# Edge matrices picked by 32-row fp32 one-hot products from masked tiles, instead of 114-row fp32r products scaled on VectorE

### What is the reference?

```python
h = jnp.einsum('bnm,bmf->bnf', a, x @ W) + b            # layer 0, then norm over nodes, silu, + x
...
ei = jnp.broadcast_to(slots[:, :, None, :], (b, n, n, d))
ej = jnp.broadcast_to(slots[:, None, :, :], (b, n, n, d))
edge_feat = jnp.concatenate([ei, ej], axis=-1)
edge_out = _mlp(edge_feat, We1, be1, ge, bge, We2, be2)  # @We1, layernorm, *ge + bge, gelu, @We2
w = adjacency * (1.0 - jnp.eye(n))
messages = jnp.einsum('bij,bijd->bid', w, edge_out)
delta = _mlp(jnp.concatenate([slots, messages], axis=-1), Wn1, bn1, gn, bgn, Wn2, bn2)
return slots + delta
```

### Which lines change?

The edge stage is rebuilt. A unit is now 128 edges (8 nodes i by 16 columns j) times 4 column tiles J times 4 graphs, 2,048 columns of hidden values; there are 256. The 64 values of r of a row i are stored to memory and read back on 24 partitions per graph. VectorE multiplies them by a fixed one-hot mask, so that the picking matrix itself carries r (25 rows used of 32: 8 for i, 16 for j, 1 for the bias), and writes the result into a ring `cuts` in tile order, 128 neighbouring columns per tile. TensorE multiplies each 32-row tile with 128 columns of node rows, in fp32, each graph in its own 32 rows of the array and its own PSUM bank. ScalarE applies gelu straight from PSUM, in two instructions (512 and 1,536 columns). The weighing keeps its form. GpSimd builds the weight blocks by a product with a mask. The node products and their store move to stage 2; the turning of the sums moves to stage 4 (`gsA` to `gsT`). In stage 2 the variance is laid out i by j, the square roots go in batches, GpSimd adds x. In stage 1 the second adjacency load has rows of 2 KB instead of 128 B. The loops of the edge stage are written out.

```diff
-                for j in range(CT):
-                    t = t0 + j
-                    tb = t // (T // TB)
-                    ins = pe.matmul(hbuf[c % 2][:, GB * D * j:GB * D * j + GB * D], pick[jh][0:R_END, P * t:P * t + P],
-                                    nodes[jh][0:R_END, GB * D * tb:GB * D * tb + GB * D], start=True, stop=True)
-                ins.then_inc(h_ready, 1)
+                def gather(u):
+                    h, i = u // HU, u % HU
+                    s = h % SLOTS
+                    if i == 0:
+                        pe.wait_ge(row_in[s], ROW_LOADS * (h // SLOTS + 1))
+                    pe.wait_ge(pk_ready, u + 1)
+                    if u >= 1:
+                        pe.wait_ge(g0_ready, u)
+                    if u >= 2:
+                        pe.wait_ge(g_ready, u - 1)
+                    picked = cuts[:, IW * N * i:IW * N * (i + 1)].rearrange("p (J e) -> p J e", J=NJ)
+                    for J in range(NJ):
+                        for a in range(GB):
+                            q = slice(32 * a, 32 * a + 32)
+                            last = pe.matmul(gather_bank(u, a)[:, D * J:D * J + D], picked[q, J],
+                                             row[s][q, D * (NJ * i + J):D * (NJ * i + J) + D], start=True, stop=True)
+                    last.then_inc(h_ready, 1)
...
+                for u in range(NU + LAG):
+                    if u < NU:
+                        gather(u)
+                    if u >= LAG:
+                        weigh(u - LAG)
...
+                    act.activation(z[u % ZR][:, 0:CH], gather_bank(u, 0)[:], ACT.Gelu).then_inc(g0_ready, 1)
+                    b0 = 512 * (3 * (u % 2) + 1)
+                    act.activation(z[u % ZR][:, CH:UW], psum[:, b0:b0 + UW - CH], ACT.Gelu).then_inc(g_ready, 1)
...
-                        v.tensor_tensor(z[c % RING].rearrange("p (t g f) -> p t g f", g=GB, f=D),
-                                        hbuf[c % 2].rearrange("p (t g f) -> p t g f", g=GB, f=D),
-                                        r.unsqueeze(3).broadcast_to([P, CT, GB, D]), ALU.mult).then_inc(z_ready, 1)
+                        v.tensor_tensor(cuts[:, IW * N * i:IW * N * (i + 1)].rearrange("p (J e) -> p J e", J=NJ),
+                                        pick[s][:, IW * N * i:IW * N * (i + 1)].rearrange("p (e J) -> p J e", J=NJ),
+                                        cst[:, C_PICK:C_ROW].rearrange("p (e J) -> p J e", J=NJ), ALU.mult).then_inc(pk_ready, 1)
...
+                    for a in range(GB):
+                        b = GB * g + a
+                        sp.dma_start(pick[s][32 * a:32 * a + K_ONE, :],
+                                     r_d[b, IW * I0:IW * (I0 + HU)].rearrange("i j -> (i j)").partition_broadcast(K_ONE)).then_inc(pk_in[s], 16)
+                    for a in range(GB):
+                        b = GB * g + a
+                        for J in range(NJ):
+                            sp.dma_start(row[s][32 * a + K_A:32 * a + K_B, :].rearrange("p (I J f) -> p I J f", J=NJ, f=D)[:, :, J],
+                                         x_d[0, b, IW * I0:IW * (I0 + HU)].rearrange("(I p) f -> p I f", p=IW)).then_inc(row_in[s], 16)
+                        sp.dma_start(row[s][32 * a + K_B:32 * a + K_ONE, :].rearrange("p (I n) -> p I n", n=NJ * D),
+                                     x_d[1, b].rearrange("(p J) f -> p (J f)", J=NJ).unsqueeze(1).broadcast_to([JW, HU, NJ * D])
+                                     ).then_inc(row_in[s], 16)
...
-                pe.matmul(o, hT[:, at], wt["Wmsg"][:], start=False, stop=False, skip_group_check=True)
+                pe.matmul(o, gsT[:, at], wt["Wmsg"][:], start=False, stop=False, skip_group_check=True)
```

More of the change, by code:

```diff
@@ L46 @@
 EPS0, EPS1 = 1e-3, 1e-5
[L49 to L63, removed]
+IW, JW = 8, 16
+NI, NJ = N // IW, N // JW
+NU = NG * NI
+UW = NJ * GB * D
+HU = 4
+HALVES = NU // HU
+SLOTS = 3
+LAG = 2
+ZR = 4
+K_A, K_B, K_ONE, K_END = 0, IW, IW + JW, 32
+C_ID, C_OFF, C_CEN, C_PICK, C_ROW, C_OFFE = 0, 128, 256, 384, 384 + IW * N, 384 + IW * N + IW
+C_ALL = C_OFFE + NJ * NI
 def constants():
@@ L72, in constants @@
     c[:, C_CEN:C_CEN + P] = eye - 1.0 / D
-    e = np.arange(P)
[L74 to L94, removed]
-    return c
[L98 to L108, removed]
+    i, j = np.arange(IW * N) // N, np.arange(IW * N) % N
+    for a in range(GB):
+        for r in range(IW):
+            c[32 * a + K_A + r, C_PICK:C_ROW] = i == r
+        for r in range(JW):
+            c[32 * a + K_B + r, C_PICK:C_ROW] = j // NJ == r
+        c[32 * a + K_ONE, C_PICK:C_ROW] = 1
+    e = np.arange(P)
+    c[e, C_ROW + e // JW] = 1
+    for J in range(NJ):
+        for I in range(NI):
+            c[:, C_OFFE + J * NI + I] = IW * I + e // JW != NJ * (e % JW) + J
+    return c
 def build(nc, x, adj, consts, w, out):
@@ L240, in _ @@
                 v.tensor_copy(vmsg[:], bank[3][:, D:2 * D])
[L242 to L263, removed]
         xin = [hT[:, CH * k:CH * k + CH] for k in range(NC)]
         adin = [big[:, 512 * i:512 + 512 * i] for i in range(4)]
-        lin = [rE[:, 256 * k:256 + 256 * k] for k in range(NC)]
+        lin = [picks[:, CH * k:CH * k + CH] for k in range(NC // 2)]
         adT = [big[:, 2560 + 512 * i:3072 + 512 * i] for i in range(2)]
@@ L293, in _ @@
                                      adj[16 * k2:16 * k2 + 16].rearrange("(c b) i j -> b i c j", b=2)[b2]).then_inc(in0[p], 16)
[L294 to L297, removed]
+                    sp.dma_start(lin[k2], adj[16 * k2:16 * k2 + 16].rearrange("g (I p) j -> (g I) (p j)", p=IW)).then_inc(in0[p], 16)
             @block.tensor
@@ L310, in turn @@
                         pe.transpose(ad_bank[:, 128 * c:128 * c + 128], adin[p][:, 128 * c:128 * c + 128], ident)
-                    for jh in range(JH):
-                        last = pe.transpose(lin_bank[:, P * jh:P * jh + P], lin[k][:, P * jh:P * jh + P], ident)
+                    for h in range(2):
+                        J = 2 * (k % 2) + h
+                        last = pe.transpose(lin_bank[:, P * h:P * h + P],
+                                            lin[k // 2].rearrange("p (e J) -> p J e", J=NJ)[:, J], ident)
                     last.then_inc(t_done, 1)
@@ L493, in build @@
-        half = lambda k: slice(256 * (k % 2), 256 * (k % 2) + 256)
+        xs = [big[:, 4096 + 512 * i:4608 + 512 * i] for i in range(2)]
+        var = picks[:, 2048:2048 + NB * N // 2]
+        VB = 4
+        ab_psum, ab_done, gram_done, var_done, sq_done, rc_done, x_psum, xs_done = map(
+            sem, ("ab_psum", "ab_done", "gram_done", "var_done", "sq_done", "rc_done", "x_psum", "xs_done"))
+        r_out = sem("r_out")
+        x_out = [sem(f"x_out{i}") for i in range(2)]
+        hm_done, hn_done, silu_done, x1_done = map(sem, ("hm_done", "hn_done", "silu_done", "x1_done"))
@@ L496, in _ @@
             def _(pool):
+                for k in range(NC):
+                    c = slice(CH * k, CH * k + CH)
+                    pool.wait_ge(silu_done, k + 1)
+                    pool.tensor_tensor(x1T[:, c], x1T[:, c], hT[:, c], ALU.add).then_inc(x1_done, 1)
                 pool.memset(wblk[:], 0.0)
-                pool.wait_ge(x1_done, 1)
-                copy_x(pool, 0)
-                split_x(pool, 0, 0)
+                pool.memset(picks[:, 0:2048], 1.0)
             @block.tensor
@@ L514, in gram @@
                     pe.wait_ge(ab_done, 4 * k + 4)
-                    if k >= 1:
-                        pe.wait_ge(jj_done, k)
-                    for gg in range(2):
-                        last = pe.matmul(bank[6][:, 256 * gg:256 * gg + 256], ones[:],
-                                         B2[p][:, 256 * gg:256 * gg + 256].rearrange("p (g h j) -> p h g j", g=GB, h=JH),
-                                         start=(gg == 0), stop=True, skip_group_check=True)
-                    last.then_inc(bb_psum, 1)
@@ L541, in gram @@
-                    last.then_inc(gram_done, 1)
-                def turn(k):
-                    pe.wait_ge(sq_done, k + 1)
-                    if k >= 1:
-                        pe.wait_ge(st_done, k)
-                    for c in range(2):
-                        last = pe.transpose(bank[7][:, 256 * (k % 2) + P * c:256 * (k % 2) + P * c + P],
-                                            sE[:, 256 * k + P * c:256 * k + P * c + P], ident)
-                    last.then_inc(st_psum, 1)
-                for k in range(NC + 3):
+                    o = bank[2 + p][:, 0:256]
@@ new lines, in gram @@
+                    for s in range(2):
+                        pe.matmul(o[N * s:N * s + N, :].rearrange("p (q j) -> p q j", j=N), ones[:, 0:N],
+                                  B2[p].rearrange("p (q s j) -> p q s j", s=2, j=N)[:, :, s], start=True, stop=False, skip_group_check=True)
+                    for q in range(4):
+                        for s in range(2):
+                            at = slice(P * q + N * s, P * q + N * s + N)
```

(155 more changed lines are left out.)

387 lines of the change are left out of this document (90 added, 297 removed).

### Where does the old version spend its time?

One profiled execution on the slowest core, in us unless ns is written; L12 is line 12 of the kernel. 1 busy time (PEld: TensorE's weight loads), 2 busy tenths in 40 slices (PEclk: granted clock), 3 DMA queues, 4 the chain that ended last, 5 costly groups with the idle time before them and its releaser, 6 DMA issues. The chain is left out here.

```text
span 1008.0 us, 33754 instructions
## 1 busy us (share of the span) xinstructions
PE 913.9 (91%) x13132; PEld 543.3 (54%) x13132; DVE 827.0 (82%) x999; ACT 736.7 (73%) x900; POOL 139.1 (14%) x334
## 2 busy tenths in 40 slices
PE   1594988839999999999999999999999999998987
PEld 1573555515555555555555555555555555556965
DVE  4377799928999988999988999988999988994565
ACT  2354799727888888888888888888888888883035
POOL 1001000011212111212111212111222111210000
PEclk9998999959999999999999999999999999998989
DMA  3892011153344343344343344344344344332304
GB/s 79 187 244 72 3 45 45 45 135 96 108 119 115 95 125 98 104 118 116 95 122 100 95 123 118 96 115 109 94 117 125 96 110 113 94 95 72 97 22 146
DMA packets 89967, 103.35 MB, mean 103 GB/s; under 512 B 30016, under 2 KB 55872, under 8 KB 88768
## 3 DMA queue, kind: packets, MB, share of 16 engines
q1 hardware_dynamic: 87360, 98.48, 37.5%
q10 hardware_dynamic: 2304, 4.20, 1.2%
q0 software_dynamic: 256, 0.00, 0.0%
HBM read 73.29 MB, written 29.36 MB: 102 GB/s over the span
## 5 line engine op out<-in xcount | busy, mean ns | idle before, releaser
L812 DVE TENSOR_TENSOR big<-psum,rE 128x1024 f32<-128x1024 f32 x512 | 625.0, 1225 | 83.7 <-PE psum L749 79.4
L836 ACT ACTIVATE big<-big 128x1024 f32<-128x1024 f32 x512 | 537.0, 1063 | 123.8 <-DVE big L812 120.1
L749 PE MATMUL psum<-nodes,pick 114*128 114x512 f32 x1024 | 378.0, 451 | 19.3 <-DMA nodes<-x_d 18.6
L766 PE MATMUL psum<-big,wblk 128*32 128x128 f32 x8192 | 330.4, 279 | 0.6 <-ACT big L836 0.6
L766 PEld LDWEIGHTS psum<-big,wblk 128*32 128x32 f32 x8192 | 193.2, 109 | 164.3 <-issue 114.2
L749 PEld LDWEIGHTS psum<-nodes,pick 114*128 114x128 f32 x1024 | 153.8, 189 | 117.5 <-issue 101.9
L459 POOL TENSOR_TENSOR X<-Xf,X 128x512 fp32r<-128x512 f32 x32 | 41.2, 1288 | 486.0 <-ACT X L485 486.0
L721 POOL COPY wblk<-wE 32x64 f32 (+1 forms) x256 | 74.9, 293 | 176.7 <-PE psum L766 140.8
L470 PE MATMUL psum<-Wbg,x1s 128*64 128x128 f32 x256 | 55.8, 302 | 0.0
L468 PE MATMUL psum<-Wag,x1s 128*64 128x128 f32 x256 | 55.7, 302 | 0.0
L468 PEld LDWEIGHTS psum<-Wag,x1s 128*64 128x64 f32 x256 | 24.9, 137 | 46.5 <-issue 46.4
(11 more groups left out here) (144 smaller groups left out, 789.6 us busy)
## 6 DMA issues: line engine op xcount, KB each, us to landing
nodes<-x_d SPq DMA_DIRECT2D x64, 512.0 KB
x_d<-X SPq DMA_DIRECT2D x32, 512.0 KB, 2.7
nodes<-x_d SPq DMA_DIRECT2D x64, 256.0 KB
pick<-s_d SPq DMA_DIRECT2D x128, 64.0 KB
hT<-in_x SPq DMA_DIRECT2D x8, 512.0 KB, 5.2
adM_d<-big ACTq DMA_DIRECT2D x16, 256.0 KB, 3.7
s_d<-X SPq DMA_DIRECT2D x32, 128.0 KB, 2.6
big<-adM_d SPq DMA_DIRECT2D x16, 256.0 KB, 2.7
```

Source lines behind the costliest of these rows:

```text
L749: ins = pe.matmul(hbuf[c % 2][:, GB * D * j:GB * D * j + GB * D], pick[jh][0:R_END, P * t:P * t + P], nodes[jh][0:R_END, GB * D * tb:GB * ...
L766: ins = pe.matmul(psS[par][32 * a:32 * a + 32, D * hf:D * hf + D], wblk[:, blk:blk + 32], z[c % RING][:, GB * D * j + D * a:GB * D * j + D ...
L812: v.tensor_tensor(z[c % RING].rearrange("p (t g f) -> p t g f", g=GB, f=D), hbuf[c % 2].rearrange("p (t g f) -> p t g f", g=GB, f=D), r.un ...
L836: act.activation(z[c % RING], z[c % RING], ACT.Gelu).then_inc(g_ready, 1)
```

### How fast was the old version?

| | |
|---|---|
| time, median of 2 runs | 1010.95 us (1010.53 to 1011.37) |
| span of the profiled execution | 1008.0 us |
| TensorE matmul busy | 913.9 us (91%) |
| TensorE weight load busy | 543.3 us (54%) |
| VectorE busy | 827.0 us (82%) |
| ScalarE busy | 736.7 us (73%) |
| GpSimd busy | 139.1 us (14%) |
| DMA | 103.35 MB, 89,967 packets, 30,016 of them under 512 B |
| granted TensorE clock, mean | 0.971 of full speed |

### What was predicted before the run?

The prediction took TensorE's own work in the edge stage to bound the kernel, with ScalarE behind it. From 1011 us its terms +20, +17, -10 and +8 summed to 1046 us, range 950 to 1200 us.

### Faster or slower?

The kernel now needs 11.1% more time.

The kernel after takes 1123.66 us in the median of 2 runs (1117.44 to 1129.88), 1.111 times the time of before, 95% interval 1.097 to 1.126. That is slower, as forecast, by 113 us where 35 us were forecast.

The account below looks back on a forecast made before the run.

Parts of the forecast that it names:

- The direction, slower: Whole kernel: predicted slower by over 2%, chance 0.60; faster by over 2% had 0.25, within 2% 0.15.
- the 1.5 us forecast: Edge stage, gather of a unit: 16 fp32 products of 32 rows, 1.22 us if row tiles overlap, taken as 1.5 us.
- the weighing instead of 1.22: Edge stage: the weighing was to stay at 1.22 us a unit of 2,048 columns.
- The term of +20 us for the edge stage: Edge stage: TensorE at 2.8 us a unit instead of 2.72, 717 us for the stage, +20 us.
- The step that failed: Edge stage: TensorE, busy 680.90 of 690 us before, sets the time and still does after, +20 us.
- +17: Behind the edge stage: 64 transposes move there from under it and stand exposed, 16.6 us for 64, +17 us.
- -10: First stage: long instead of short pieces in the adjacency load give back about 10 of 17.0 us of waiting.
- +8 us: Ahead of the edge stage: last reciprocals, their store and the first load now stand alone, about +8 us by estimate.
- forecast +15: Outside the edge stage: the transposes +17, the adjacency load -10 and the work ahead of the stage +8 us, together.
- The way to the other side: Edge stage: row tiles hide weight loads, gather 1.1 us, ScalarE sets 2.4 us a unit, kernel near 944 us; no own chance.
- The stated way up: Edge stage: row tiles load weights one after another, 2.5 us a gather, kernel near 1300 us; no chance of its own.

### Why was the prediction right in its direction and wrong in its size?

**The direction, slower, came out by luck; the reason given for it did not.** The forecast was 1046 us, against 1123.7 us measured, because 32-row fp32 gathers would make TensorE's unit of 2,048 columns longer (2.8 us instead of 2.72). Undisturbed, the unit takes 2.12 us: 1.11 us for 16 products in four row tiles instead of the 1.5 us forecast, 1.01 us for the weighing instead of 1.22. The term of +20 us for the edge stage had the wrong sign for the products themselves: with TensorE's program in a loop and the node rows loaded for the first three of 64 loads only, so that code and operands were at hand, the stage took 565 us instead of 696, -131 us. The weight loads of 128 columns, 207 ns each on average, overlapped: 32 of them and their products fit in 1.11 us. The Trainium skill, "TensorE: Matmul & The Clock Gate", Part 3 on packing small matmuls, states that row tiles overlap in loads and products; the trace agrees.

**The main cause of the loss: the replicated loads crowd the DMA, and TensorE starves behind them, most of it for its own code.** The new edge stage took 799.9 us against 696.2, with the DMA 73% busy instead of 40%. TensorE stood idle 168 us, of which 150 us were 46 pauses; nearly all of this time stands at multiples of 256 instructions and ends 1.5 to 2.4 us after a 16 KB code packet has landed. With TensorE's program put back into a loop the kernel took 1021.0 us instead of 1123.7, and TensorE waited 108 us for node rows instead of 150 us for code; with the node rows loaded only for three of 64 loads and the code written out, 950.6 us; with both, 880.5 us. So the written-out code costs 103 us beside all node rows and 70 us beside few, and the loads of the node rows cost 141 us with the loop and 173 us with the code written out.

**The step that failed: that TensorE's own work sets the time of the edge stage, +20 us, with nothing for the DMA.** The sum had terms for engines and none for the stage's transfers, data or code. The stage took 103.7 us more, with TensorE idle for 168 us of it. Each load of four units brings r on 24 partitions per graph and node rows four times over, 1.57 MB in 24 transfers. TensorE alone would use it up in 8.5 us; the kernel with TensorE in a loop needs 11.2 us a load, and there SyncE issues without a pause (0.3 us of waiting in 470). Fewer issues alone did not help: where the looped kernel brought a quarter of its 512-byte packets, it took 1003.2 us with 12 issues a load and 963.4 us with 24. Whether the issues or the packets limit the kernel with all its data stays open. By an estimate from the packets' durations, and if the loads of r and of the rows of nodes i share their engines, 8 of the 16 DMA engines have 10.6 us of work in the 11.1 us of a load there, and 11.9 in 12.5 us in the kernel after.

**The written-out loops were seen and not priced.** They are free under other conditions: the kernel before with its TensorE loop written out took 1006.8 us against 1009.9 for before, measured beside it. There 256 instructions last about 9 us and the DMA is 40% busy; in the new stage they last 4.2 us where nothing disturbs TensorE, and the DMA is 73% busy. With the same code and the node rows left out (DMA at 35%) the pauses sank from 150 to 51 us. So fast use of code costs something even beside light loads, and the full queues make it about three times as much. Slow use of code beside full queues was not tried.

**The clock adds to most of the pauses.** After a long pause a gather takes 2.09 us instead of 1.17, at a granted clock of 0.50 (1.2 GHz). In the new stage the granted clock falls to 0.50 at 34 times, for 188 us in all; in the edge stage before, at none. TensorE is busy for 632 us in the stage, against 553 us for the same products with operands and code at hand, so 79 us of the 235 us between the two stages are longer work, mostly at the lower clock; the other 156 us are idle time.

**Outside the edge stage the terms were +17, -10 and +8 us; the sum, forecast +15, came to +4.** The transposes moved behind the stage take 9.5 us, not 17. TensorE's wait for the adjacency load in the first stage fell from 17.0 to 9.3 us, 7.7 us for the forecast 10. The wait ahead of the first gather grew from 15.0 to 38.4 us, far more than the 8 us forecast, but the work ahead of it ended earlier, so that the first gather stands at 218.8 us against 218.6.

**The way to the other side, 944 us by row tiles that hide their weight loads, had its condition come true.** The kernel did not get there, because its price assumed that TensorE or ScalarE would set the pace. With code and operands at hand it took 880.5 us, below that price: TensorE set the pace at 2.12 us a unit, and ScalarE needed 1.9 us (497 us for 256) instead of 2.4. The stated way up, row tiles that load their weights one after another, did not happen: a gather took 1.11 us instead of 2.5.

### What carries over to other kernels?

Sum the transfers of a stage as its engines are summed: bytes and packets per unit against the time in which the fastest engine uses them up. The mean DMA share doesn't tell how evenly a load spreads: loads onto 24 partitions kept 12 packets in flight here. When a change makes TensorE faster and writes its program out, its code is one more stream in the same DMA; look for pauses "by issue" at equal distances in instructions, and keep a dense, long TensorE stage in a loop wherever the data queues are full. Replicating operands on partitions by many broadcast loads can take longer than the products that they feed: here 11.2 us against 8.5 us for four units.

### What did the runs show of the hardware?

- Four row tiles of 32 rows with 128-column weights in fp32: 32 matmul instructions in 1.11 us, 35 ns each, against 32 ns for the four column tiles of the weighing with 32-column weights.
- A loop of about 1,600 TensorE instructions was not fetched again at each turn: 7 code packets between 260 and 910 us.
- TensorE's code arrives in blocks of 256 instructions, and a pause in the middle of a group of equal products can be a wait for the next block. The longest was 8.5 us with the DMA three quarters busy, and 2.6 us with it 35% busy. The packet took 1.25 us in the first case and 1.17 us in the second, so it was late because it started late, and TensorE went on 1.2 to 2.4 us after it had landed.
- A load onto 24 partitions kept 12 packets in flight, not 16: in the kernel that loaded nearly nothing else, exactly 12 were in flight for 40% of the time, and none for 41%. Such a load left 12 packets of 4 bytes, and a load onto 8 partitions left 8.
- Fewer issues for the same data packets made the kernel slower (1003.2 against 963.4 us). The cause is open.
